# Finding the rows of source nodes with comparisons on VectorE, and making the output products of a slot's x and first activations in the edge layers

## The diff under test

The table in DRAM goes. Preparation stores `run_ends`: per tile of slots the destination of each slot that ends a run, and elsewhere a number that matches no node. For each tile of edges VectorE counts how many tiles begin at or below the source (`count_tiles`, `pick_tiles`), GpSimd gathers that tile's row of `run_ends` for each edge (`load_ends`), and VectorE compares it with the source (`match`); four operations at the end (`find_rows`) make `src_row`. The output products of a slot's x and first activations leave the node stage: it stores `slot_x` and `slot_r1`, and the edge layers load them and multiply there. The first eight gathers of the first edge layer are made at the end of the node stage. In preparation the weights that are needed first are loaded first and have a semaphore of their own.

```diff
 # node stage, TensorE
-                    nc.tensor.matmul(e2[:, j, :], re[h][:, cut], m.MG1[:, :], start=True, stop=True,
-                                     skip_group_check=True)
-                    last = nc.tensor.matmul(e2[:, j, P:2 * P], xdT[h][:, cut], m.W0f[:, :], start=False,
-                                            stop=True, skip_group_check=True)
+                    last = nc.tensor.matmul(e2[:, cut], re[h][:, cut], m.MG1[:, 0:P], start=True, stop=True)
 # node stage, SyncE
-                    sp.dma_start(edge_rows(m.skip_rows, edge), rows_s[h][:, :, P:2 * P]
-                                 ).then_inc(rows_stored[h], 16)
+                    sp.wait_ge(xdT_ready[h], i + 1)
+                    settle(sp, passed_sp)
+                    sp.dma_start(m.slot_x[:, bass.DynSlice(edge, ET)], xdT[h][:, :]).then_inc(xd_stored[h], 16)
+                    sp.wait_ge(re_ready[h], i + 1)
+                    settle(sp, passed_sp)
+                    sp.dma_start(m.slot_r1[:, bass.DynSlice(edge, ET)], re[h][:, :]).then_inc(re_stored[h], 16)
 # node stage, VectorE
+            def count_tiles(i):
+                for k in range(CHUNK):
+                    col = bass.DynSlice(i * CHUNK + k, 1)
+                    nc.vector.tensor_scalar(below[:, k, :], m.tile_first[:, :], m.src_f[:, col], 0.0, ALU.is_le,
+                                            ALU.add, accum_out=count[:, col]).then_inc(counted, 1)
+            def pick_tiles(i):
+                dve.wait_ge(counted, CHUNK * (i + 1))
+                cols = bass.DynSlice(i * CHUNK, CHUNK)
+                nc.vector.tensor_scalar(tile_of[:, cols], count[:, cols], 1.0, 0.0, ALU.subtract, ALU.max
+                                        ).then_inc(tile_ready, 1)
+            def match(i, h):
+                dve.wait_ge(ends_loaded[h], 32 * (i + 1))
+                reuse(dve, matched[h], i)
+                for j in range(ER):
+                    col = bass.DynSlice(i * CHUNK + h * ER + j, 1)
+                    last = nc.vector.scalar_tensor_tensor(out=hit[h][:, j, :], in0=ends_in[h][:, j, :],
+                                                          scalar=m.src_f[:, col], in1=m.slot_pos[:, :],
+                                                          op0=ALU.is_equal, op1=ALU.mult,
+                                                          accum_out=found[:, col])
+                last.then_inc(matched[h], 1)
...
+            def step(i, norms=True, ahead=True, found_all=False):
                 mask(i)
                 sums(i, 0)
+                if ahead:
+                    count_tiles(i + 2)
                 if norms:
                     first_norm(i - 1, 0)
                     first_norm(i - 1, 1)
+                if ahead:
+                    pick_tiles(i + 2)
                 sums(i, 1)
+                match(i, 0)
+                match(i, 1)
+                if found_all:
+                    find_rows()
                 if norms:
                     add_bias(i - 1)
                     second_norm(i - 1)
                 add_constant(i, 0)
                 add_constant(i, 1)
 # node stage, GpSimd (put_slots and find_rows, four transfers each a call, are gone)
+            def load_ends(i):
+                pool.wait_ge(tile_ready, i + 1)
+                for h in range(2):
+                    if i > 0:
+                        pool.wait_ge(matched[h], i)
+                    for j in range(ER):
+                        col = i * CHUNK + h * ER + j
+                        nc.gpsimd.indirect_dma_start(
+                            out=ends_in[h][:, j, :], out_offset=None, in_=m.run_ends,
+                            in_offset=bass.IndirectOffsetOnAxis(ap=tile_of[:, col:col + 1], axis=0),
+                        ).then_inc(ends_loaded[h], 16)
+            for i in range(STEPS):
+                gather(i)
+                load_ends(i)
+            pool.wait_ge(rows_found, 4)
...
+            for col in range(EARLY * ER):
+                nc.gpsimd.indirect_dma_start(
+                    out=m.early[col // ER][:, col % ER, :], out_offset=None, in_=m.y1_table, ...
 # edge layers
-            pipeline(sp, UNITS, [(load_skip, -1), (store, 5 if final else 4)])
+            straight(UNITS, [(load_own, -1)] + [(load_skip, -1)] * final + [(store, 5 if final else 4)])
...
+                        nc.tensor.matmul(pr[q % 2][:, j, 0:P], own_in[q][:, cut], m.W0f[:, :],
+                                         start=True, stop=False)
+                        last = nc.tensor.matmul(pr[q % 2][:, j, 0:P], re[q][:, cut], m.G3[:, :],
+                                                start=False, stop=True)
...
+                    nc.tensor.matmul(pr[q % 2][:, j, :], re[q][:, cut], m.MG2[:, :], start=True, stop=True,
+                                     skip_group_check=True)
+                    last = nc.tensor.matmul(pr[q % 2][:, j, P:2 * P], own_in[q][:, cut], m.MG1[:, P:2 * P],
+                                            start=False, stop=True, skip_group_check=True)
...
-            pipeline(pe, UNITS, [(turn, 0), (products, 2)] + [(turn_back, 5)] * final)
+            straight(UNITS, [(turn, 0), (products, 2)] + [(turn_back, 5)] * final)
...
-                pipeline(dve, UNITS, [(sums, 1), (add_skip, 3), (add_own, 1), (add_constant, 3)])
+                pipeline(dve, UNITS, [(sums, 1), (add_skip, 3), (add_own, 1)])
 # preparation
-            nc.gpsimd.iota(own[:, :, :], pattern=[[1, N // 125], [0, WORDS]], base=0, channel_multiplier=N // 125
-                           ).then_inc(owned, 1)
...
-            sp.dma_start(m.row_of_node.rearrange("(p n) c -> p (n c)", p=125),
-                         own.rearrange("p n c -> p (n c)")).then_inc(own_out, 16)
```

More of the change, by code:

```diff
@@ L29 @@
 RING = 4
+EARLY = 4
 LAST_NODE = N - NT
@@ L34 @@
 SKIP = 1 << 21
-WORDS = 16
 LN_EPS = 1e-5
@@ L98, in lay_out @@
     m.skip_rows = nc.dram_tensor("skip_rows", (EP, D), F32).ap()
-    m.row_of_node = nc.dram_tensor("row_of_node", (N * WORDS, 1), I32).ap()
+    m.slot_x = nc.dram_tensor("slot_x", (P, EP), F32).ap()
+    m.slot_r1 = nc.dram_tensor("slot_r1", (P, EP), F32).ap()
+    m.run_ends = nc.dram_tensor("run_ends", (TILES, P), F32).ap()
     m.dst_list = nc.dram_tensor("dst_list", (EP + 2, 1), I32).ap()
@@ L127, in lay_out @@
     m.dst_idx = sb("dst_idx", [P, TILES], I32)
-    m.slot_to = sb("slot_to", [P, TILES], I32)
     m.final_to = sb("final_to", [P, TILES], I32)
-    m.slot_row = sb("slot_row", [P, TILES + WORDS - 1], I32)
-    m.src_word = sb("src_word", [P, TILES], I32)
+    m.src_f = sb("src_f", [P, TILES])
+    m.tile_first = sb("tile_first", [P, TILES])
+    m.slot_pos = sb("slot_pos", [P, P])
     m.src_row = sb("src_row", [P, TILES], I32)
@@ L137, in lay_out @@
     m.slots = sb("slots", [P, EP])
+    m.early = [sb(f"early{n}", [P, ER, P]) for n in range(EARLY)]
     return m
@@ L181, in prepare @@
         cols = sb("cols", [P, 4, TILES])
-        eq = sb("eq", [P, 2, TILES])
+        eq = sb("eq", [P, TILES])
+        goes_on = sb("goes_on", [P, 2, P])
+        ends = sb("ends", [P, 2, P])
+        ones = sb("ones", [1, P])
+        pos_i = sb("pos_i", [P, P], I32)
         W1 = sb("W1", [P, 2, P])
@@ L207, in prepare @@
         eq_ready = sem("eq_ready")
+        ones_ready = sem("ones_ready")
+        goes_on_ready = sem("goes_on_ready")
+        ends_ready = sem("ends_ready")
+        ends_out = sem("ends_out")
         idx_done = sem("idx_done")
+        w_first = sem("w_first")
         w_in = sem("w_in")
@@ L252, in _ @@
                              ).then_inc(index_in, 16)
-            sp.wait_ge(att_made, 3)
+            sp.wait_ge(ends_ready, 2)
+            sp.dma_start(m.run_ends[0:HI, :], ends[:, 0, :]).then_inc(ends_out, 16)
+            sp.dma_start(m.run_ends[HI:TILES, :], ends[0:LO, 1, :]).then_inc(ends_out, 16)
+            sp.wait_ge(att_made, 2)
             sp.wait_ge(picks, 3)
@@ L258, in _ @@
             sp.dma_start(m.att_consts, att[:, :]).then_inc(att_out, 16)
-            sp.wait_ge(own_out, 16)
+            sp.wait_ge(ends_out, 32)
             sp.wait_ge(att_out, 16)
-        loads = [
-            (m.W1_0[:, :], a["W1"][0]), (W1[:, 0, :], a["W1"][1]), (W1[:, 1, :], a["W1"][2]),
+        first_loads = [
             (W2[:, :, :], a["W2"].rearrange("l k n -> k l n")),
             (Wf[:, :, :], a["Wf"].rearrange("(l k) n -> k l n", k=P)),
+            (W1[:, 0, :], a["W1"][1]), (W1[:, 1, :], a["W1"][2]),
+            (b2[:, :], a["b2"].rearrange("l k -> k l")),
+        ]
+        loads = [
+            (m.W1_0[:, :], a["W1"][0]),
             (m.Wq[:, :], a["Wq"]), (m.Wk[:, :], a["Wk"]), (m.Wv[:, :], a["Wv"]), (m.Wo[:, :], a["Wo"]),
             (m.b1[:, :], a["b1"].rearrange("l k -> k l")),
-            (b2[:, :], a["b2"].rearrange("l k -> k l")),
             (m.scale[:, :], a["eps"].rearrange("(o l) -> o l", o=1).to_broadcast([P, LAYERS])),
@@ L277, in prepare @@
         ]
+        FIRST_DMAS = len(first_loads)
```

(195 more changed lines are left out.)

26 lines of the change are left out of this document (3 added, 23 removed).

## The program it belongs to

```python
def _gin_conv(h, src, dst, eps, W1, b1, W2, b2):
    agg = segment_sum(h[src], dst, num_segments=N_NODES)
    z = (1.0 + eps) * h + agg
    return relu(z @ W1 + b1) @ W2 + b2
xs = [x]; h = x
for l in range(3):
    h = _gin_conv(h, src, dst, eps[l], W1[l], b1[l], W2[l], b2[l]); xs.append(h)
out = concatenate(xs, axis=-1) @ Wf + bf
x = layernorm(x + out)                       # first half
...                                          # per edge: scores, softmax over dst, weighted sum
x = layernorm(x + attention(x, edge_attr, src, dst))
```

## The kernel as it stood

| what | us |
|---|---|
| median of 3 runs (lowest, highest) | 2169.95 (2169.29, 2170.42) |
| the profiled execution's own time | 2182.53 |
| its span | 2180.8 |
| busy in the span: TensorE, weight load | 1838.9, 1534.5 |
| busy in the span: VectorE, ScalarE, GpSimd | 1504.1, 1209.3, 1585.8 |
| waits in the first 80 us: TensorE for the last weight transfer | 35.6 |
| window 80 to 560: TensorE, VectorE, ScalarE, GpSimd busy | 478.80, 355.79, 281.87, 366.63 |

### Its profile

How to read it: one execution, slowest core, us unless ns; L and a number is a source line. 1 busy time by engine, 2 the same in 40 slices (tenths; PEclk the granted TensorE clock), 3 DMA queues, 4 the chain that set the end, 5 groups by cost and what they waited for, 6 DMA issues and landing times. The chain is left out here.

```text
span 2180.8 us, 45773 instructions
## 1 busy us (share of the span) xinstructions
PE 1838.9 (84%) x11647; PEld 1534.5 (70%) x11647; DVE 1504.1 (69%) x5481; ACT 1209.3 (55%) x2859; POOL 1585.8 (73%) x1586
## 2 busy tenths in 40 slices
PE   1999999999999999999756666577777988888884
PEld 1899999999998988989644444455555766666663
DVE  2477777777777777777757676799993666556663
ACT  0556556565565565555446665577773455555554
POOL 2777777777777777777577775777766677777766
PEclk9999999999999999999989999655558999999997
DMA  3556656656656556565457777455553222222210
GB/s 114 161 186 190 205 182 197 205 178 202 197 169 212 181 181 207 173 198 194 143 153 199 198 201 195 126 145 149 146 136 102 61 61 61 62 60 61 58 33 14
DMA packets 347747, 321.22 MB, mean 147 GB/s; under 512 B 79871, under 2 KB 259970, under 8 KB 347268
## 3 DMA queue, kind: packets, MB, share of 16 engines
q1 hardware_dynamic: 293684, 244.75, 34.6%
q0 software_dynamic: 50176, 74.55, 14.4%
q10 hardware_dynamic: 3808, 1.06, 0.2%
HBM read 138.65 MB, written 186.04 MB: 149 GB/s over the span
## 5 line engine op out<-in xcount | busy, mean ns | idle before, releaser
L1049 POOL DMA_INDIRECT gs_l<-y_table,src_row x392 | 397.3, 1013 | 154.9 <-issue 91.2
L1062 PE MATMUL pt_l<-ident,gs_l 128*128 128x128 f32 x392 | 107.1, 365 | 185.2 <-DMA gs_l<-y_table,src_row 184.9
L887 POOL DMA_INDIRECT gs<-in_x_dram,src_idx x196 | 190.1, 970 | 99.3 <-issue 58.8
L1384 POOL DMA_INDIRECT gs_at<-x_table,src_row x196 | 197.0, 1005 | 77.8 <-issue 56.5
L1394 POOL DMA_INDIRECT out_dram<-fin_at,final_to x196 | 199.0, 1016 | 72.4 <-issue 57.8
L907 POOL DMA_INDIRECT src_row<-row_of_node,src_word x196 | 204.1, 1042 | 59.8 <-issue 59.8
L898 POOL DMA_INDIRECT row_of_node<-slot_row,slot_to x196 | 196.2, 1001 | 59.8 <-issue 59.5
L891 POOL DMA_INDIRECT gd<-in_x_dram,dst_idx x196 | 188.0, 959 | 59.8 <-issue 59.8
L1062 PEld LDWEIGHTS pt_l<-ident,gs_l 128*128 128x128 f32 x392 | 48.2, 170 | 257.2 <-issue 131.5
L853 DVE TENSOR_TENSOR u<-ob,cf 128x512 f32<-128x512 f32 x98 | 67.5, 689 | 181.6 <-PE ob L637 177.9
L616 PE MATMUL yb<-MG,r 128*128 128x128 f32 x1568 | 191.0, 275 | 0.0
(11 more groups left out here) (210 smaller groups left out, 5385.3 us busy)
## 6 DMA issues: line engine op xcount, KB each, us to landing
x_in<-in_x_dram SPq DMA_DIRECT2D x98, 256.0 KB
y_table<-y1s SPq DMA_DIRECT2D x98, 256.0 KB
y_table<-y2s SPq DMA_DIRECT2D x98, 256.0 KB, 3.8
x_table<-x1s SPq DMA_DIRECT2D x98, 256.0 KB, 2.1
out_dram<-fins SPq DMA_DIRECT2D x98, 256.0 KB, 3.1
skip_in_l<-skip_rows SPq DMA_DIRECT2D x196, 128.0 KB
dst_wide<-dst_list SPq DMA_DIRECT2D x49, 256.5 KB
y_table<-rows_s SPq DMA_DIRECT2D x98, 128.0 KB
```

The costliest lines, as they stand in the source:

```text
L887: nc.gpsimd.indirect_dma_start(out=gs[h][:, j, :], out_offset=None, in_=a["x"], in_offset=bass.IndirectOffsetOnAxis(ap=m.src_idx[:, col:co ...
L1049: nc.gpsimd.indirect_dma_start(out=gs[q][:, j, :], out_offset=None, in_=src_table, in_offset=bass.IndirectOffsetOnAxis(ap=m.src_row[:, col ...
L1062: last = nc.tensor.transpose(pt[q % 2][:, j * P:(j + 1) * P], gs[q][:, j, :], m.ident[:, :])
L1384: nc.gpsimd.indirect_dma_start(out=gs[q][:, j, :], out_offset=None, in_=m.x1_table, in_offset=bass.IndirectOffsetOnAxis(ap=m.src_row[:, co ...
```

## Expected

The prediction took a VectorE ring to bound the node stage, with TensorE and GpSimd below the limit. From 2170 us, 49 us added there and 25 gained elsewhere gave 2194 us, range 2140 to 2232.

## Measured

Slower: a run takes 1.9% more time than it did.

The changed kernel takes 2209.93 us (median of 4 runs, 2207.69 to 2213.37) against 2169.72 us for the kernel before (median of 4): a ratio of 1.0186, 95% interval 1.0169 to 1.0204. It is slower by 40.2 us. The two traces differ by 25.2 us (spans 2206.0 and 2180.8); the rest is that the profiled execution of before lay 12.6 us over its median and that of after 2.2 us under its own, and no trace shows where those lie. The kernel before comes out at two levels, why is open: in a later series five of its runs took 2167.29 to 2171.97 us and two took 2180.02 and 2182.65, and its profiled execution is like those two.

The account below looks back on a forecast made before the run.

Parts of the forecast that it names:

- a ring: Node stage: VectorE's 15.0 us between adds, 3.6 us of products and signals make 19.5 us; search lengthens the step to 22.1.
- The sizes of the operations: VectorE's search in a node step: 0.34 us per count, 0.27 per match, 2.6 us in all with the picking add.
- The base of the step: Node stage before the change: 49 steps of 21.1 us each, from one second-half add to the next.
- Preparation: Before the node stage: no longer writing and queuing behind the 3.2 MB node table gains about 15 us.
- Eight gathers ahead of the first edge layer: First edge layer: eight gathers, paced by GpSimd at about 1.3 us each, are made before it, gaining about 10 us.
- the added products: Edge layers: the products moved there fit TensorE's idle time.
- TensorE's relief: Node stage: 1.76 us of products removed per step; TensorE alone would need 19.4 us and not be the limit.
- The way to a faster kernel that was named: Node stage: eight VectorE operations under 1.7 us, step about 20.8 us, time about 2130 us; chance of faster 0.24.

## Looking back

### Why the prediction was right, and where its terms were off

The forecast was slower, 2194 us, 24 over before; measured were 2209.93, 40.2 over before, and 25.2 between the two traces. The direction rests on a mechanism that the runs bear out. That the sum came so near is luck: the node stage cost 20 us more than forecast, and preparation and the first edge layer gave back 20 us more. The 16 us by which the forecast fell short are close to the 15 us that lie between the traces and the medians, which no trace shows.

- **The main cause is a ring, and it was named.** The two halves of a node step share one bank of output rows. In each of the 49 steps VectorE's work between the add of the second half and the add of the next first half, then the 16 products that this add frees, then the second half's add, follow on each other. The search put nine operations into the first part and lengthened it from 15.0 to 17.5 us. It was forecast to make the step 22.1 us; the median step was 22.17. With the search left out the median step was 19.65 us and the kernel took 2089.17 us; with the same search moved into VectorE's wait for the second half's products, 19.66 us and 2091.84 us. So the place of 2.5 us of VectorE work costs 118 us of 2210, and with that work in the wait the kernel is 3.7% faster than before (ratio 0.9631, interval 0.9605 to 0.9658).
- **The sizes of the operations were right.** 0.34 us for a count of 196 columns and 0.27 for a match of 128 were estimated from neighbouring operations, and these are the measured distances; nothing was added by their accumulators (0.08 us, overlapped). The Trainium skill (VectorE: DVE Perf Modes, section "The TRN2 errata — SBUF-src ops pay a fixed extra latency per instruction") gives (N + 151)/0.96 ns for a float32 add of two tensors. The trace agrees: 0.69 us for the adds of the constants, of 512 columns, and 0.36 for the last addition of the search, of 196 columns, where the formula gives 0.36.
- **The base of the step was mis-sized.** The forecast took 21.1 us for all 49 steps, from one late step. The mean was 20.71: 20.54 in nearly all of the first half and up to 22 in the second, where TensorE at times waited for GpSimd's gathers. So the node stage lost 69 us, not 49.
- **Preparation was mis-sized the other way**, 15 us for 29.7. Putting the 3.2 MB table write back alone moved the node stage's start from 25.7 to 49.4 us: the index loads were queued behind it. The remaining 6 us are put down to the earlier weights; no run shows it.
- **Eight gathers ahead of the first edge layer** were put at 10 us; that layer became 15.5 us shorter, 256.8 us for 272.3. With the gathers ahead and the products left in the node stage it took 259.7 us, with the products moved and no gathers ahead 269.8, so some 3 us came with the moved products. The second edge layer took 276.1 us with the added products and 277.3 without them (275.0 before): they cost the edge layers nothing, as forecast.
- **TensorE's relief was worth almost nothing here**, as forecast, because it was no longer the limit. With the search kept and the products put back in the node stage the step rose by 0.29 us, not 1.74, and the kernel took 2229.72 us. With the products moved and the old table kept, GpSimd's 16 transfers of 1.31 us held the step at 20.8 us, as long as before, and the kernel took 2187.68 us. Before, TensorE and GpSimd had both been within a few tenths of the limit.
- **The way to a faster kernel that was named** wanted VectorE's operations of the search to cost under 1.7 us a step. They cost 2.5. The way that the runs found was not named: the same work inside VectorE's wait, which the trace of before showed as 4.01 us long.

### What to carry to other kernels

When work moves to an engine with spare time, look for the spare time's place: a wait that is imposed by another engine is free as long as it lasts (here 2.5 us, just filled), a stretch that another engine waits for is not. Draw the ring (who frees the bank, who needs it, what lies between in fixed order), add the new work, and compare with the busy engine's step; then put the new operations into the wait. Take the base from the mean over all steps, not from one.

### What the runs showed of the hardware

TensorE's granted clock in the second edge layer went with its own work there. With two output products a unit of 256 slots its mean was 0.59 before and 0.58 in the changed kernel with the products put back in the node stage, nearer the lower of its two levels (1.2 and 2.4 GHz); with four it was 0.99 after and 0.97 with the products moved and the old table kept, nearly the upper one. Windows of 200 us, of before and after, columns as above:

```profile
1400.00:1600.00 200.00, 143.81 (x600) 108.10 (x600) 188.45 (x752) 144.79 (x375) 154.28 (x151) 0.59 0.59 148
```

```profile
1420.00:1620.00 200.00, 135.36 (x902) 104.38 (x900) 187.70 (x747) 144.39 (x375) 153.34 (x154) 0.99 0.69 198
```

TensorE is busy for less time with half as many records again. The layer's pace hardly changed: GpSimd made 151 and 154 transfers, and VectorE was busy for 188 us in both.
